# Features of an attention in blocks of four heads' rotary columns, with the contents in blocks of their own

### What is the reference?

```python
kv_c = x @ W_kv
kv_c = kv_c * jax.lax.rsqrt(jnp.mean(kv_c * kv_c, axis=-1, keepdims=True) + EPS) * g_kv
q_c = x @ W_q
...
k_content = heads(kv_c @ W_kdec, HEAD_DIM)      # HEAD_DIM = 8
v = heads(kv_c @ W_vdec, HEAD_DIM)
q_content = heads(q_c @ W_qdec, HEAD_DIM)
k_rope = heads(x @ W_krope, ROPE_DIM)           # ROPE_DIM = 32
q_rope = heads(q_c @ W_qrope, ROPE_DIM)
q_rope = _apply_rope(q_rope, cos, sin)
k_rope = _apply_rope(k_rope, cos, sin)
q = jnp.concatenate([q_content, q_rope], axis=-1)
k = jnp.concatenate([k_content, k_rope], axis=-1)
scores = jnp.einsum('bhqd,bhkd->bhqk', q, k) * scale
scores = jnp.where(causal[None, None], scores, jnp.float32(-jnp.inf))
attn = jax.nn.softmax(scores, axis=-1)
out = jnp.einsum('bhqk,bhkd->bhqd', attn, v)
...
x = _layernorm(x + _L0_attn_ref(x, ...), axis=-1)
x = _layernorm(x + _L0_ffn_ref(x, ...), axis=-1)
```

### Which lines change?

The feature tile becomes 10 blocks of 128 columns: four blocks of keys' rotary columns, four of queries', and one of contents for each. A rotary block holds four heads, of which band j of 32 columns in block i is head 4j + i; the columns of the two rotary weights are loaded in that order by eight transfers. Stacking goes by groups of four heads: a band of 32 rows of four blocks is copied at once into rows 0 to 95 of a stack. The two content blocks' high and low parts are written to DRAM by four transfers, and each group's contents are read back from there into rows 96 to 119, eight rows at a time. SyncE issues four transfers to DRAM in a batch, and twelve stack copies for each of the four groups. The maxima of a group are turned by one transpose into 16 rows of 128, and ScalarE issues the two transfers into `qs` after the exponents of the same step.

```diff
 P = 128
 NT = T // P
 RMS_EPS, LN_EPS = 1e-6, 1e-5
-BH = P // FD
-FR = BH * FD
-SLOTS = (2 * NH + BH - 1) // BH * BH
-FB = SLOTS // BH
 HG = 4
+RB = RD * NH // P
+FB = 2 * RB + 2
...
-SHARES = ((0, 3), (3, 6), (6, 8))
 PARTS = 3
 FT = 3
 
 
-STACK_STEPS = ((18, 18, 22, 24, 24, 25), (30, 32, 33, 34, 34, 37), (41, 43, 45, 45, 46, 46))
+BOUNCE_STEP = 18
+STACK_STEPS = ((18, 18, 19, 19), (21, 21, 22, 22), (31, 31, 32, 32), (41, 41, 42, 42))
...
     put(0, "load_residual", -1, 0, 0)
-    for share, steps in enumerate(STACK_STEPS):
+    put(BOUNCE_STEP, "bounce", 1, 0, 0)
+    for g, steps in enumerate(STACK_STEPS):
         for n, step in enumerate(steps):
-            put(step % SB, "stack", int(step < SB), share, n)
+            put(step % SB, "stack", int(step < SB), g, n)
...
+        late[(2 * PS * g - ROWS_LEAD) % SB].append(("send_rows", 0 if g else 1, g, 0))
...
         steps.append(("exp", 0, n // PS, n % PS))
+        steps += late[n]
...
-STACKED = 16 * PARTS * BH
+STACKED = 16 * 2 * PARTS
+BOUNCED = 16 * 4
...
-        feat = sb("feat", [P, FT, SLOTS, FD])
+        feat = sb("feat", [P, FT, FB, P])
...
+        content_dram = nc.dram_tensor("contents_kept", (2, 2, P, T), f32, kind="Internal").ap()
...
                     elif kind == "stack":
 
                         if k == 0:
-                            if u == 0:
-                                n, made = use[("features", 1, NT - 1, 2)]
-                                after(sp, s_read[n], made)
-
-                            after(sp, s_exp, SB * (c - 1) + PS * SHARES[u][1])
-                        n, part = k // PARTS, k % PARTS
-                        stack, source = ((ks, (hi, lo, hi)), (qs, (hi, hi, lo)))[n]
-                        for i in range(BH):
-                            h0, h1, f0, f1 = slots_of(n, i, u)
-                            sp.dma_start(stack[part * FD:part * FD + FD, h0:h1:BH, :].bitcast(f32),
-                                         source[part][i * FD:i * FD + FD, f0:f1, :].bitcast(f32)).then_inc(s_stk[n][u], 16)
-                    elif kind == "rows":
-                        for n, ready in enumerate((s_mh, s_ml)):
-                            after(sp, ready, GROUPS * c + u + 1)
-                            sp.dma_start(qs[3 * FD + n:3 * FD + n + 1, HG * u:HG * u + HG, :].bitcast(f32),
-                                         rows[:, 0, n, :].bitcast(f32)).then_inc(s_row[u], 16)
+                            after(sp, s_exp, SB * (c - 1) + 2 * PS * (u + 1))
+                        n = k % 2
+                        stack, parts = ((ks, (0, 1, 0)), (qs, (0, 0, 1)))[n]
+                        for a, part in enumerate(parts):
+                            if k < 2:
+                                dst = stack[RD * a:RD * a + RD, HG * u:HG * u + HG, :]
+                                src = (hi, lo)[part][RD * u:RD * u + RD, RB * n:RB * n + RB, :].bitcast(f32)
+                            else:
+                                after(sp, s_bounce, BOUNCED * c + BOUNCED)
+                                dst = stack[PARTS * RD + HD * a:PARTS * RD + HD * a + HD, HG * u:HG * u + HG, :]
+                                src = content_dram[n, part, HG * HD * u:HG * HD * u + HG * HD, :].rearrange("(h d) t -> d h t", d=HD)
+                            sp.dma_start(dst.bitcast(f32), src).then_inc(s_stk[n][u], 16)
+                    elif kind == "bounce":
+                        n, made = use[("features", 1, NT - 1, 2)]
+                        after(sp, s_read[n], made)
+                        for n in range(2):
+                            after(sp, s_stk[n][GROUPS - 1], STACKED * c)
+                            for part, source in enumerate((hi, lo)):
+                                sp.dma_start(content_dram[n, part], source[:, 2 * RB + n, :].bitcast(f32)).then_inc(s_bounce, 16)
...
-            load(s_w0, (wqkv[:, :], w_qkv), (wkr[:, :], w_krope), (wqr[:, :], w_qrope),
+            for dst, src in ((wkr[:, :], w_krope), (wqr[:, :], w_qrope)):
+                dst, src = dst.rearrange("p (i j r) -> p j i r", i=RB, r=RD), src.rearrange("p (j i r) -> p j i r", i=RB, r=RD)
+                load(s_w0, *((dst[:, j], src[:, j]) for j in range(P // RD)))
+            load(s_w0, (wqkv[:, :], w_qkv),
                  (cos_sb[:, :, :], cos.rearrange("(n p) d -> p n d", p=P)),
                  (sin_sb[:, :, :], sin.rearrange("(n p) d -> p n d", p=P)))
...
-                        rope = feat[:, u % FT, NH * n:NH * n + NH, HD:]
+                        rope = feat[:, u % FT, RB * n:RB * n + RB, :].rearrange("p b (j r) -> p (b j) r", r=RD)
                         pool.tensor_tensor(out=rope, in0=rope, in1=turned[n][:, :, :], op=ALU.add).then_inc(s_rope, 1)
...
-                        parts = bank[:, 0:3 * P].rearrange("p (n h d) -> p n h d", n=3, h=NH)
-                        act.activation(vn[:, u, :, :], parts[:, 2, :, :], ACT.Copy).then_inc(s_vn, 1)
-                        act.activation(feat[:, u % FT, NH:2 * NH, 0:HD], parts[:, 0, :, :], ACT.Copy)
-                        act.activation(feat[:, u % FT, 0:NH, 0:HD], parts[:, 1, :, :], ACT.Copy,
+                        act.activation(vn[:, u, :, :], bank[:, 2 * P:3 * P].rearrange("p (h d) -> p h d", h=NH),
+                                       ACT.Copy).then_inc(s_vn, 1)
+                        act.activation(feat[:, u % FT, 2 * RB + 1, :], bank[:, 0:P], ACT.Copy)
+                        act.activation(feat[:, u % FT, 2 * RB, :], bank[:, P:2 * P], ACT.Copy,
                                        scale=rr[:, u:u + 1]).then_inc(s_read[n], 1)
...
                     elif kind == "features":
                         if u == 0:
 
-                            for which in range(2):
-                                for share in range(len(SHARES)):
-                                    blocks = {f for i in range(BH) for f in range(*slots_of(which, i, share)[2:])}
-                                    if blocks & set(range(4 * k, 4 * k + 4)):
-                                        after(act, s_stk[which][share], STACKED * c)
+                            if k < 2:
+                                for stacked in s_stk[k]:
+                                    after(act, stacked, STACKED * c)
+                            else:
+                                after(act, s_bounce, BOUNCED * c)
                         after(act, s_made[n], made)
                         f0, f1 = 4 * k, min(4 * k + 4, FB)
-                        act.activation(hi[0:FR, f0:f1, u * P:u * P + P],
-                                       bank[0:FR, 0:(f1 - f0) * P].rearrange("p (f t) -> p f t", t=P),
+                        act.activation(hi[:, f0:f1, u * P:u * P + P],
+                                       bank[:, 0:(f1 - f0) * P].rearrange("p (f t) -> p f t", t=P),
                                        ACT.Copy).then_inc(s_hi, 1)
...
-                        act.activation(rows[:, 0, 0, :], psum[0:HG, 7, :], ACT.Copy).then_inc(s_mh, 1)
+                        act.activation(rows[:, 0, :], psum[0:HG * NT, 7, 0:P], ACT.Copy).then_inc(s_mh, 1)
+                    elif kind == "send_rows":
+                        for n, ready in enumerate((s_mh, s_ml)):
+                            after(act, ready, GROUPS * c + u + 1)
+                            row = qs[3 * FD + n:3 * FD + n + 1, HG * u:HG * u + HG, :].bitcast(f32)
+                            act.dma_start(row.rearrange("o h (t p) -> o (h t) p", p=P),
+                                          rows[:, n, :].bitcast(f32)).then_inc(s_row[u], 16)
...
-                        dve.tensor_tensor(lo[0:FR, f0:f1, u * P:u * P + P],
-                                          bank[0:FR, 0:(f1 - f0) * P].rearrange("p (f t) -> p f t", t=P),
-                                          hi[0:FR, f0:f1, u * P:u * P + P].bitcast(f32), ALU.subtract).then_inc(s_read[n], 1)
+                        dve.tensor_tensor(lo[:, f0:f1, u * P:u * P + P],
+                                          bank[:, 0:(f1 - f0) * P].rearrange("p (f t) -> p f t", t=P),
+                                          hi[:, f0:f1, u * P:u * P + P].bitcast(f32), ALU.subtract).then_inc(s_read[n], 1)
...
-                            a = dve.tensor_reduce(nm[:, g % 2, 1, 2 * (u % 2):2 * (u % 2) + 2],
+                            a = dve.tensor_reduce(nm[:, g % 2, 2 * (u % 2):2 * (u % 2) + 2, 1],
                                                   psum[:, MAX_BANKS[m % 3], :].rearrange("p (a c) -> p a c", a=2), AX.X, ALU.max, negate=True)
                         else:
                             for i, qt, c0 in MAX_STEPS[k]:
                                 h = 2 * (u % 2) + i
-                                a = dve.tensor_reduce(nm[:, g % 2, qt, h:h + 1], psum[:, MAX_BANKS[m % 3], c0:c0 + (qt + 1) * P],
+                                a = dve.tensor_reduce(nm[:, g % 2, h, qt:qt + 1], psum[:, MAX_BANKS[m % 3], c0:c0 + (qt + 1) * P],
...
```

(40 more changed lines are left out.)

### What did one profiled run look like?

How to read it: one execution, slowest core, us unless ns; L and a number is a source line. 1 busy time by engine, 2 the same in 40 slices (tenths; PEclk the granted TensorE clock), 3 DMA queues, 4 the chain that set the end, 5 groups by cost and what they waited for, 6 DMA issues and landing times.

```text
span 1717.0 us, 29434 instructions
## 1 busy us (share of the span) xinstructions
PE 1423.4 (83%) x8928; PEld 976.3 (57%) x8928; DVE 1170.5 (68%) x2995; ACT 697.1 (41%) x1396; POOL 546.3 (32%) x903
## 2 busy tenths in 40 slices
PE   6687979797979797979797979797978675999997
PEld 3364646464646464646464646464646453788886
DVE  3465767676867676768686868686858474777776
ACT  2143535353535353535353535253525343333331
POOL 4223334343434343434343424242434133100000
PEclk7688988898989898989798989798979786999999
DMA  1425251515251515152515152515151521122211
GB/s 29 126 67 139 73 153 49 155 58 149 66 152 59 152 59 153 56 152 65 154 56 154 58 150 64 153 55 153 62 151 56 152 69 43 23 61 60 53 46 51
DMA packets 140615, 160.45 MB, mean 93 GB/s; under 512 B 31856, under 2 KB 74064, under 8 KB 140560
## 3 DMA queue, kind: packets, MB, share of 16 engines
q1 hardware_dynamic: 140560, 159.76, 33.6%
HBM read 19.73 MB, written 13.11 MB: 19 GB/s over the span
## 4 chain that ended last, share of the span: by engine, by line
PE 33%; SPq 19%; issue 16%; POOL 10%; DVE 10%; DMA 7%; ACT 4%; POOLq 0%; DVEq 0%; ACTq 0%
SPq L419 18%; PE psum L1076 4%; PE psum L1039 4%; DMA qs<-lo 4%; PE psum L1059 4%; PE psum L1161 4%; DMA qs<-rows 3%; POOL probs L553 2%; PE psum L1025 2%; POOL feat L537 2%; PE psum L1122 2%; ACT probs L664 2%; PE psum L1124 2%; PE psum L1123 2%; PE psum L1041 2%
## 5 line engine op out<-in xcount | busy, mean ns | idle before, releaser
L795 DVE TENSOR_REDUCE nm<-psum 128x1 f32<-128x512 f32 (+2 forms) x768 | 356.7, 503 | 225.9 <-PE psum L1041 224.5
L664 ACT ACTIVATE probs<-psum 128x512 f32<-128x512 f32 x640 | 369.6, 597 | 300.5 <-PE psum L1059 291.8
L1039 PE MATMUL psum<-ks,qs 120*128 120x512 f32 (+3 forms) x1024 | 350.9, 387 | 104.6 <-DMA qs<-lo 73.7
L1059 PE MATMUL psum<-qs,ks 122*128 122x512 f32 (+3 forms) x1024 | 343.7, 398 | 68.8 <-DMA qs<-rows 65.7
L1039 PEld LDWEIGHTS psum<-ks,qs 120*128 120x128 f32 x1024 | 219.9, 215 | 119.1 <-issue 110.5
L1059 PEld LDWEIGHTS psum<-qs,ks 122*128 122x128 f32 x1024 | 182.2, 209 | 110.5 <-issue 82.4
L1041 PE MATMUL psum<-maskb,identb 128*128 128x128 bf16 x1024 | 241.6, 246 | 0.0
L1076 PE MATMUL psum<-probs,va 128*32 128x512 f32 (+3 forms) x2048 | 182.0, 503 | 3.6 <-POOL probs L553 3.1
L553 POOL TENSOR_SCALAR_AFFINE_SELECT probs<-probs 128x256 f32<-128x256 f32 (+1 forms) x384 | 176.4, 492 | 0.1
L1041 PEld LDWEIGHTS psum<-maskb,identb 128*128 128x128 bf16 x1024 | 106.9, 104 | 120.9 <-issue 89.5
L548 POOL TENSOR_TENSOR tick<-mhalf 128x1 f32<-128x1 f32 x128 | 25.9, 202 | 369.6 <-ACT probs L664 369.4
(11 more groups left out here) (140 smaller groups left out, 2267.6 us busy)
## 6 DMA issues: line engine op xcount, KB each, us to landing
ks<-hi SPq DMA_DIRECT2D x224, 160.0 KB
qs<-hi SPq DMA_DIRECT2D x224, 160.0 KB
ks<-lo SPq DMA_DIRECT2D x112, 160.0 KB
qs<-lo SPq DMA_DIRECT2D x112, 160.0 KB
ks<-hi SPq DMA_DIRECT2D x64, 80.0 KB
qs<-hi SPq DMA_DIRECT2D x64, 80.0 KB
xn<-in_x SPq DMA_DIRECT2D x16, 256.0 KB, 5.1
xr<-in_x SPq DMA_DIRECT2D x16, 256.0 KB, 4.9
```

The source lines that it names most:

```text
L664: act.activation(probs[:, (u // 2) % 2, PS * (u % 2) + k, :], psum[:, 4 + m % 2, :], ACT.Exp, scale=SCALE).then_inc(s_exp, 1)
L795: a = dve.tensor_reduce(nm[:, g % 2, qt, h:h + 1], psum[:, MAX_BANKS[m % 3], c0:c0 + (qt + 1) * P], AX.X, ALU.max, negate=True)
L1039: pe.matmul(dst, qs[0:3 * FD, 2 * u + i, qt * P:qt * P + P], ks[0:3 * FD, 2 * u + i, 0:w], start=True, stop=False)
L1059: a = pe.matmul(psum[:, 4 + m % 2, c0:c0 + w], ks[0:3 * FD + 2, h, kt * P:kt * P + P], qs[0:3 * FD + 2, h, kt * P:T], start=True, stop=True)
```

### How fast was the old version?

| what | value |
|---|---|
| time, median of 3 runs | 1725.39 us (1716.44 to 1732.52) |
| the profiled execution's own time | 1718.67 us |
| its span | 1717.0 us |
| PE busy | 1423.4 us (83%) |
| VectorE (DVE) busy | 1170.5 us (68%) |
| ScalarE (ACT) busy | 697.1 us (41%) |
| GpSimd (POOL) busy | 546.3 us (32%) |
| mean granted TensorE clock | 0.879 of full speed |
| hardware DMA queue q1 | 140560 packets, 159.76 MB, 33.6% of 16 engines' span |
| chain that ended last | PE 33%, SyncE's issues (SPq) 19%, issue 16%, POOL 10%, DVE 10%, DMA 7%, ACT 4% |

### Faster or slower?

The edit saved 3.8% of the run time.

The changed kernel takes 1660.92 us (median of 4 runs, 1656.43 to 1666.95), 0.962 of the time before, with a 95% interval of 0.956 to 0.968; the kernel before, timed beside it, took 1728.95 us (median of 4 runs, 1716.44 to 1733.02). The profiled execution took 1666.95 us, with a span of 1665.2 us.

A forecast was written before the change was run, and what follows sets the result against it. The prediction took PE to set attention's pace, stopping for SyncE twice in each batch. Its terms, 25 + 50 + 25 - 30 - 8 = 62 us gained, gave 1664 us, between 1630 and 1715.

The forecast's parts named there:

- the copies: First score matmul of each batch, waiting for SyncE's copies: about 18.4 us instead of 20, gaining 25 of 73.7 us.
- The step on the rows: Exponent's matmul, waiting for maximum rows behind the second share in SyncE's program: ScalarE's queue gains 50 of 65.7 us.
- Fewer transposes on PE: Feature tiles and groups' maxima: 64 and 192 transposes fewer, 70 us of busy time, 25 us taken as time.
- ScalarE's issuing: 128 row transfers on ScalarE, which also feeds PE's exponent steps: 83 us at 0.65 us each, 30 us charged.
- The start: Reordered weight loads: six added issues, 5 us, and some 3 us for many small pieces; 8 us charged.
- The way to the other side: DRAM trip and 32-row copies land late, ScalarE stalls, 4 us a batch each: about 1760 us; slower by over 1%, 0.15.

### Why the prediction came out right, and which of its terms did not

The forecast of 1664 us was met (1660.92 us, 0.962 of the time before, interval 0.956 to 0.968), but by luck. Two terms of its sum were far off and cancelled: the copies gave some 33 us more than forecast, the rows some 45 us less.

**The main cause: the first group's copies are ready sooner.** The first score matmul of a batch waits for stack copies; before, for 18 copies of 40 rows, now for four transfers to DRAM and twelve copies. The bytes ahead of it are nearly the same (18 x 160 KB = 2880 KB; 10 x 256 KB + 6 x 64 KB = 2944 KB). From the first issue to the last landing it took 20.4 us before and 17.2 us now, 3.2 us less, nearly all of it in the issues (14.8 to 11.9 us until the last one begins). Some 0.6 us of that is one issue of an unrelated small transfer, which stood among the 18 copies and now comes behind the first group's. PE's wait for these copies fell from 73.7 to 30.3 us over the kernel, and what the trace leaves unattributed ahead of the same matmul from 26.3 to 11.2 us; the span fell by 51.8 us, and a batch from 85.6 to 82.2 us on average, 3.5 us before rounding. That PE loses what these copies lose was shown by delaying them: with each content block written to DRAM twice (1 MB more a batch), everything else of the change in place, they were ready 2.3 us later, PE waited 62.9 us for them, a batch took 2.2 us longer, and the kernel took 1715.07 us, 0.998 of the kernel before (0.995 to 1.001). Two other explanations are small: with PE's old number of transposes put back the changed kernel took 1675.18 us, and with the rows' part alone, which holds about two thirds of the work taken off VectorE and ScalarE, the kernel before took 1717.2 us. That the whole stretch counts, and not the landing by itself, fits copies of 39 rows in place of 40 in the kernel before: the last copy landed in 4.66 us instead of 5.59, but each issue took 0.83 us instead of 0.77, the first share was ready after 20.2 us instead of 20.4, and the kernel took 1713.46 us, 0.997 of the time (0.995 to 0.999). Fewer issues with everything else as before were not tried.

**The forecast of that term was too small.** It took 25 us, 1.6 us in each of 16 batches, from 18.4 us until the copies are ready (sixteen issues at 0.8 us and a landing of 5.6 us) against 20. They were ready after 17.2 us against 20.4, 3.2 us, and PE's waits ahead of the first matmul fell by 43.4 + 15.1 = 58.5 us. One price for all issues was wrong, though the sum came out near (11.9 us for 12.8): in the batch looked at the transfers to DRAM cost 0.35 to 0.45 us each, the six 32-row copies 0.51 to 1.38 us, and the copies of eight rows 1.2 us for the first two and 0.30 us for the others.

**The step on the rows failed.** The forecast said that the two transfers of a group's maximum rows came late because they stood behind stack copies in SyncE's order, and took 50 of PE's 65.7 us of waiting for them as gain; the wait is still 60.6 us. In the trace before, VectorE finished the rows of group 0 at 932.38 us (start us, us, what) and SyncE issued them from 933.48:

```profile
931.71 0.67 DVE L800 TENSOR_TENSOR rows<-psum,rows 4x512 fp32r<-4x512 f32 x1
933.48 1.30 SPq L424 DMA_DIRECT2D qs<-rows  x2
```

The order thus cost 1.1 us of a wait of 3.9, and the second transfer took 3.3 us to land. With the rows' part of the change alone, put into the kernel before, the time was 1717.2 us, 0.996 of it (0.993 to 1.000). In the changed kernel the rows leave at once, but land 5.8 us after their issue, where the stack copies of a later group keep the DMA engines at a share of 0.98. The cause of that was shown: with a quarter of the bytes in the rotary copies of the group that is under way at that time (three of its four heads left out), the wait was 16.2 us and the kernel took 1611.62 us. Yet ScalarE's queue is needed: with the rows back in SyncE's order PE's matmuls waited 109.9 us for them in the changed kernel, which took 1704.82 us, 44 us more. So its worth depends on the new copies.

**The smaller terms.** Fewer transposes on PE: 25 us forecast, 14 us when the old number was put back alone (1675.18 us; 18 by the ratios to the kernel before). ScalarE's issuing: 30 us charged; PE's wait for the exponents on ScalarE rose by 15.1 us, from 3.0 to 18.1. PE's transposes of features also wait more for VectorE's low parts, 13.4 us instead of 2.5; the forecast did not have that. The start: 8 us charged, of which 3 us for small pieces had no row behind them; the first transposes begin at 10.77 us instead of 7.05, so 3.7 us. Laid together from the traces: 43.4 + 15.1 (copies) + 5.1 (rows) + 15.2 (PE's busy time) - 15.1 (ScalarE) - 10.9 (low parts) - 3.7 (start) = 49 us, where the span fell by 51.8. The sum lays waits and busy time side by side; that each counts in full is not shown.

**The way to the other side did not open.** It had the contents' trip through DRAM and the 32-row copies land late and ScalarE wait for the stacks, 4 us a batch each, for about 1760 us. Twice 4 us in 16 batches are 128 us, which on top of the forecast of 1664 would be 1792 us, so that figure does not follow from its terms. The transfers to DRAM landed in 2.5 us in the median, while six rotary copies were still being issued, the last copy of the first group in 5.36 us instead of 5.59, and ScalarE waited 9.4 us in all for contents:

```profile
ACT hi L659 <- DMA ks<-contents_kept: 9.4, 5, 3.4
```

```profile
DMA to landing us min/median/max: 2.0/2.5/4.2
```

What stays open: with the contents written twice the profiled span grew by 42.5 us, of which the batches at 2.2 us each are 28.5, and by the first store of a batch's output that kernel was already 17.6 us behind (247.3 against 229.7 us). The traces explain most of these 17.6. Some 5.9 us were lost before the first write to DRAM (the first batch's last transposes begin at 57.48 us instead of 51.57): PE's pairs of matmuls for the rotary columns took 2.07 us there from 19.5 us on, and 1.12 us in the changed kernel's trace. Since no content had been written yet, this is no effect of the writes. In the first 260 us PE's waits for the copies and the unattributed time ahead of the same matmul came to 22.0 us instead of 13.2. Also open is the end of the pipeline: between the 14th and the 15th of the 16 stores it takes 61.6 us before and 50.2 us after, 11.4 us of the 51.8, while up to the first store the changed kernel loses 5.0 us. With the contents written twice that stretch is as short (46.6 us), so the sooner copies are hardly its cause; it was not followed up.

### What carries over to other kernels?

Where a chain of transfers releases the next stage, count from its first issue to its last landing, and read both the price of an issue by its shape and how full the DMA engines are; here 3.2 us less in that chain, in the batch looked at, goes with 3.5 us less in each batch, and that is most of a gain of nearly four per cent. A small transfer that is late may be late to be issued or late to land: compare when its data was ready, when it was issued and when it landed before crediting another queue. A change that makes bulk copies fill the DMA engines can slow a small transfer beside them, as here the rows, which landed in 5.8 us instead of 3.3; so look for the small ones that somebody waits for.

### What did the runs show of the hardware?

The busy share of the DMA engines differed with the shape of the copies: 0.59 with 40 rows, 0.65 with 39 and 0.94 with 32 rows, which carry four heads instead of two. These are windows of the first share's copies (us, busy times, then the granted clock, the DMA share and GB/s): copies of 40 rows, of 39 rows, and of 32 rows after the change.

```profile
897.00:911.00 14.00, 13.54 (x92) 7.74 (x90) 12.33 (x32) 6.35 (x12) 6.75 (x11) 1.00 0.59 176
```

```profile
890.00:905.00 15.00, 14.37 (x96) 8.19 (x95) 13.32 (x34) 7.01 (x15) 7.16 (x12) 1.00 0.65 163
```

```profile
868.00:884.00 16.00, 13.44 (x90) 7.59 (x88) 12.51 (x32) 6.73 (x14) 8.06 (x12) 1.00 0.94 214
```

With one row less in every copy, 2.5% fewer bytes, the engines were busier (0.65 against 0.59) and copies landed sooner (4.66 against 5.59 us), while an issue rose from 0.77 to 0.83 us. The Trainium skill, DMA: Bandwidth & Descriptors, section "Why a DMA increments its semaphore by 16 and not by 1", says that a transfer from such a queue runs on the largest number of engines up to 16 that divides its slowest dimension on both sides. By that rule one estimates 10 engines for 40 rows, 13 for 39 and 16 for 32, or shares of 0.63, 0.81 and 1. The windows lie near that for 40 and 32 rows (0.59 and 0.94); with 39 rows the share of 0.65 stayed well below 0.81. The slower issues may have held it there, which was not shown.

A higher share did not move bytes in proportion: 214 GB/s at a share of 0.94 against 176 at 0.59. The Trainium skill, SBUF — State Buffer, section "Door 1: The DMA port swizzle (why `[64,N]` ≈ `[32,N]`)", says that partitions 0 to 31, and also 0 to 63, reach only 8 of 16 ports, with an asymptote of about 218 GB/s. The 214 GB/s of the 32-row copies lie near that, but the window holds transfers of other shapes too, another stretch of such copies moved 222 GB/s (889.5 to 900 us, share 0.98), and no run here varied the partitions; so no run here shows that limit.

After a wait TensorE's clock adds to the wait's price. These are the stretches right behind PE's wait for the first copies, before and after the change, in the same form:

```profile
916.30:921.50 5.20, 5.18 (x18) 3.81 (x19) 2.48 (x5) 1.79 (x3) 0.47 (x2) 0.50 0.02 6
```

```profile
884.15:889.50 5.35, 5.34 (x20) 3.63 (x21) 3.04 (x7) 1.79 (x3) 1.42 (x4) 0.68 0.86 187
```

After 5.3 us without a matmul the granted clock stood at 0.50, the lower level of 1.2 GHz, for 5.2 us, which is 2.6 us of work at full speed lost; after a wait of 2.3 us it was 0.68 in the mean of 5.35 us, which is 1.7 us. So about 0.9 us of the 3.5 us that a batch gained came with the clock, an estimate from this one batch.
